# The gate product computed token by token from split state halves, with a fourth DMA transpose per tile

**Profiler page.** How to read it: one execution, slowest core, us unless ns; L and a number is a source line. 1 busy time by engine, 2 the same in 40 slices (tenths; PEclk the granted TensorE clock), 3 DMA queues, 4 the chain that set the end, 5 groups by cost and what they waited for, 6 DMA issues and landing times.

```text
span 1297.2 us, 24302 instructions
## 1 busy us (share of the span) xinstructions
PE 1244.0 (96%) x6648; PEld 631.7 (49%) x6769; DVE 1136.9 (88%) x2644; ACT 1042.2 (80%) x1846; POOL 1019.4 (79%) x2097
## 2 busy tenths in 40 slices
PE   3999999999999999999999999999999999999885
PEld 1445555555555555555555555555555555555442
DVE  6878989999998999999999899998999989998785
ACT  5657888888888888888888888888888888887776
POOL 1226888888888888888888888888888888888744
PEclk9999999999999999999999999999999999999998
DMA  8533455456556555655555555464564554434211
GB/s 250 132 100 77 97 128 130 107 116 139 124 131 134 123 107 122 135 130 126 139 119 102 130 127 138 119 135 116 111 136 119 138 127 99 102 89 94 64 45 65
DMA packets 363054, 153.20 MB, mean 118 GB/s; under 512 B 326684, under 2 KB 329128, under 8 KB 362920
## 3 DMA queue, kind: packets, MB, share of 16 engines
q1 hardware_dynamic: 360280, 148.50, 50.0%
q10 hardware_dynamic: 2640, 3.15, 0.7%
HBM read 38.08 MB, written 33.55 MB: 55 GB/s over the span
## 4 chain that ended last, share of the span: by engine, by line
PE 92%; issue 2%; ACT 2%; DMA 1%; DVE 1%; POOL 1%; SPq 0%; ACTq 0%; POOLq 0%; DVEq 0%
PE bankZ L1106 25%; PE bankG L1106 25%; PE bankH L1106 25%; PE bankF L1137 7%; PE bankY L1151 4%; PE bankK L1192 2%; PE bankK L1193 2%; DMA y<-in_W_zs 1%; DMA qT<-q 0%; ACT squares_out L669 0%; ACT squares_out L664 0%; DMA xT<-tT 0%; POOL rsqrt L474 0%; PE bankK L1189 0%; PE bankK L1188 0%
## 5 line engine op out<-in xcount | busy, mean ns | idle before, releaser
L1106 PE MATMUL bankZ<-xT,wz_hi 128*128 128x512 f16 x1024 | 305.7, 380 | 6.7 <-DMA xT<-tT 5.1
L1106 PE MATMUL bankH<-xT,wh_hi 128*128 128x512 f16 x1024 | 304.6, 379 | 0.0
L599 ACT ACTIVATE bankG<-bankG,raw_biases,inverse_scales 128x512 f32<-128x512 f32 x128 | 96.1, 751 | 150.1 <-PE bankG L1106 150.1
L1106 PE MATMUL bankG<-h_hi,wg_hi 128*128 128x512 f16 x512 | 194.1, 379 | 1.8 <-DVE h_lo L908 1.8
L1106 PE MATMUL bankZ<-xT,wz_lo 128*128 128x512 f16 x512 | 194.6, 380 | 0.0
L1106 PE MATMUL bankG<-h_hi,wg_lo 128*128 128x512 f16 x512 | 194.1, 379 | 0.0
L1106 PE MATMUL bankH<-xT,wh_lo 128*128 128x512 f16 x512 | 194.1, 379 | 0.0
L1106 PE MATMUL bankG<-h_lo,wg_hi 128*128 128x512 f16 x512 | 194.1, 379 | 0.0
L509 POOL TENSOR_SCALAR q<-q_plus_magic 128x512 bf16<-128x512 f32 x118 | 176.6, 1496 | 0.0
L1106 PEld LDWEIGHTS bankH<-xT,wh_hi 128*128 128x128 f16 x1024 | 100.1, 98 | 120.9 <-DVE h_scaled L997 0.5
L997 DVE TENSOR_TENSOR_SCAN h_scaled<-one_minus_z,h_scaled,bankH 128x512 f32<-128x512 f32 x120 | 152.1, 1267 | 0.6
(11 more groups left out here) (179 smaller groups left out, 2960.5 us busy)
## 6 DMA issues: line engine op xcount, KB each, us to landing
x_ring<-in_x SPq DMA_DIRECT2D x32, 1024.0 KB, 5.7
out_dram<-x_ring SPq DMA_DIRECT2D x128, 256.0 KB, 2.2
xT<-x_split SPq DMA_TRANSPOSE x124, 3.2
tT<-t_split SPq DMA_TRANSPOSE x118, 3.1
qT<-q SPq DMA_TRANSPOSE x118, 2.5
raw_g<-in_W_g SPq DMA_DIRECT2D x1, 1024.0 KB, 6.1
x_ring<-in_weight ACTq DMA_DIRECT2D x1, 1024.0 KB, 5.4
y<-in_W_zf ACTq DMA_DIRECT2D x1, 512.0 KB, 7.5
```

The source lines that it names most:

```text
L599: nc.scalar.activation(pG[:, :], pG[:, :], ACT.Sigmoid, bias=raw_b[:, 2, b:b + 1], scale=inv[:, 2:3]).then_inc(gate_ready, 1)
L1106: last = nc.tensor.matmul(ps[:, :], *operands[n], start=n == 0, stop=n == 3 * NB - 1)
```

**Old kernel.**

| what | value |
|---|---|
| time, median of 3 | 1299.6 us (1299.54 to 1299.84) |
| the profiled execution, its own time | 1299.3 us |
| its span in the profile | 1297.2 us |
| TensorE (PE) busy | 1244.0 us, 96% |
| VectorE (DVE) busy | 1136.9 us, 88% |
| ScalarE (ACT) busy | 1042.2 us, 80% |
| GpSimd (POOL) busy | 1019.4 us, 79% |
| queue q1 (x, out and the DMA transposes) | 148.50 MB, 50.0% of 16 engines |
| chain that ended last, by engine | PE 92%, issue 2%, ACT 2%, DMA 1%, DVE 1%, POOL 1% |
| stage 0 to 60 us (opening), PE busy | 37.96 us |
| stage 60 to 1160 us, PE busy | 1094.31 us |
| stage 1160 to 1220 us (last slots), PE busy | 59.48 us |
| stage 1220 to 1297 us (tail), PE, DVE, ACT, POOL busy | 52.21, 52.82, 56.21, 37.20 us |

**Reference program.**

```python
u = layernorm(x)
z_f, z_s = sigmoid(u @ W_zf + b_zf), sigmoid(u @ W_zs + b_zs)          # 256 columns each
v_f, v_s = u @ W_hf + b_hf, u @ W_hs + b_hs
h = scan over tokens of  h[t] = (1 - z[t]) * h[t-1] + z[t] * v[t]      # fast and slow halves, joined to 512
y = sigmoid(h @ W_g + b_g) * h
x = x + layernorm(y)

a = layernorm(x) @ Hadamard(512) / sqrt(512)
scale = max(|a|, per token) / 7;  q = clip(round(a / scale), -8, 7) * scale
x = x + layernorm(q @ ternary(weight).T)
```

**Change tried.**

- The gate product takes the two 16-bit halves of the state as the stationary operand, in blocks of 128 tokens, and W_g's halves as the moving one. Its output has tokens on the partitions. It writes two banks in turn, is cut into three pieces at different places of the slot, and has one pass more, which adds the bias: three partial bf16 rows of b_g against a matrix of ones. The rows are prepared on VectorE in slot 4; ScalarE's sigmoid has no bias any more.
- A fourth DMA transpose for each tile turns the state's two halves, 256 KB, and GpSimd adds them to the state in token layout (`state_joined`).
- y comes out in token layout, in SBUF, and is not transposed. Its statistics and the sum read SBUF where they read bank Y.
- The levels are narrowed by ScalarE instead of GpSimd, also in the last ten tiles, where TensorE transposed them before. The ffn product writes two banks in turn.
- The refill of the x ring goes tile by tile. Lags and orders of all engines are new; in the tail, `due` says which tiles each operation has reached.

```diff
-LX, LY, LT, LF = 5, -9, -10, -14
-
-
-XS, XN, XH, XL, XD = 6, 4, 4, 4, 4
-SC, SH, SL = 0, -1, -1
-G, GL, Y, YT, YS, T, TM, TV = -4, -4, -5, -8, -9, -9, -10, -10
-TN, TB, TW, TH, TL, TD = -10, -11, -11, -11, -11, -11
-HD, QM, QV, QC, QD = -12, -12, -12, -12, -13
-FF, FM, FA, FV, FN, SUM, OUT = -13, -14, -14, -14, -14, -14, -14
+LX, LY, LT, LF = 5, -7, -8, -12
+
+
+XS, XN, XH, XL, XD = 6, 5, 4, 4, 4
+SC, SH, SL, SD, SJ = -1, -1, -1, -1, -6
+G1, G2, G3, GL, Y, YS, T, TM, TV = -5, -6, -6, -6, -6, -6, -7, -8, -7
+TN, TB, TC, TW, TH, TL, TD = -8, -9, -9, -9, -9, -9, -10
+HD, QM, QL, QI, QV, QN, QD = -10, -10, -10, -10, -11, -11, -11
+FF, FM, FA, FV, FN, SUM, OUT = -12, -11, -12, -12, -12, -13, -13
+LATE = 10
...
+    def due(s, lag, late):
+
+        def reached(s):
+            if s < N:
+                return s + lag
+            return min(N - 1, s + late if late < lag else max(s + lag, min(s + late, 2 * s - N + 1 + lag)))
+
+        return range(max(reached(s - 1) + 1, N + lag), reached(s) + 1)
...
-        h_hi = sb("h_hi", [P, 2, NB, D], F16)
-        h_lo = sb("h_lo", [P, 2, NB, D], F16)
+        h16 = sb("h_split", [P, 2, NB, 2, D], F16)
+        hT = sb("hT", [P, 2, 2, NB, D], F16)
         b_blocks = sb("bias_blocks", [P, P], F32)
-        yb = sb("y", [P, 2, NB, D], F32)
+        g_bias = sb("gate_bias_rows", [P, D], BF16)
...
+        hj, yb = raw_g[:, 0, :], raw_g[:, 1:3, :]
         b_row = qv
+        g_row, g_piece = u1, tn[:, 0:D // 2].bitcast(BF16)
         had_f = fn[:, 0:P]
...
-            return pZ if f_tail(k) and (k - N - FF) % 2 == 0 else pF
+            return pT if k % 2 else pF
 
         def f_sum(k):
-            return y_sum[:, 2, :] if f_tail(k) and (k - N - FF) % 2 == 0 else y_sum[:, 1, :]
-
-        def y_bank(k):
-            return pH if y_tail(k) and (k - N - YT) % 2 == 0 else pY
+            return y_sum[:, 1 + k % 2, :]
+
+        def gate_bank(k):
+            return pY if k % 2 else pG
 
...
+            def refill(k):
+
+                step, c, i = k // BODY, k % BODY // NB, k % NB
+                sp.wait_ge(stored[i], step * (16 * B) + 16 * (c + 1))
+                if k >= 1:
+                    sp.wait_ge(x_more, k * 16)
+                sp.dma_start(ring[:, step % held, c, i, :], x_t[c, step + held, i, :, :]).then_inc(x_more, 16)
+
...
+            def state_transposed(k):
+
+                c, b = k % BODY // NB, k % NB
+                sp.wait_ge(h_lo_ready, k + 1)
+                if k >= 1:
+                    sp.wait_ge(hT_in, k * 16)
+                else:
+                    sp.wait_ge(weights, 2)
+                if k >= BODY:
+                    sp.wait_ge(hj_ready, chunk_end(k) - BODY)
+                dst = hT[:, c, :, :, b * P:(b + 1) * P].rearrange("p h i t -> p (h i) t")
+                sp.dma_start_transpose(dst, h16[:, c, b, :, :].rearrange("p h d -> p (h d)")).then_inc(hT_in, 16)
...
-            def levels_narrowed(k):
-                gp.wait_ge(qv_ready, k + 1)
-                if after(k, 1):
-                    gp.wait_ge(qT_in, k * 16)
-                gp.tensor_tensor(carrier[:, 4:5], magic[:, :], magic[:, :], ALU.mult)
-                gp.tensor_scalar(q16[:, :], qv[:, :], MAGIC, None, ALU.subtract).then_inc(q_ready, 1)
-
-            def slot(s, j):
+            def state_joined(k):
+
+                c, i = k % BODY // NB, k % NB
+                gp.wait_ge(hT_in, chunk_end(k) * 16)
+                if k >= 1:
+                    gp.wait_ge(y_ready, k)
+                else:
+                    gp.wait_ge(weights, 3)
+                gp.tensor_tensor(hj[:, :], hT[:, c, 0, i, :], hT[:, c, 1, i, :], ALU.add).then_inc(hj_ready, 1)
...
-            def gate_sigmoid(k, kj):
+            def gate_sigmoid(k):
                 act.wait_ge(g_ps, k + 1)
-                b = kj % NB
-                nc.scalar.activation(pG[:, :], pG[:, :], ACT.Sigmoid, bias=raw_b[:, 2, b:b + 1],
-                                     scale=inv[:, 2:3]).then_inc(gate_ready, 1)
...
+            def levels_narrowed(k):
+                act.wait_ge(qv_ready, k + 1)
+                if k >= 1:
+                    act.wait_ge(qT_in, k * 16)
+                nc.scalar.activation(q16[:, :], qv[:, :], ACT.Copy, bias=-MAGIC).then_inc(q_ready, 1)
...
+                if s == 4:
+                    ve_.wait_ge(got_grow, 16)
+                    link(v.tensor_scalar(g_row[:, :], g_row[:, :], power[:, 2:3], XSCALE * HSHIFT, ALU.mult, ALU.mult))
+                    link(v.tensor_scalar(g_row[:, :], g_row[:, :], power[:, 1:2], None, ALU.mult))
+                    for n in range(3):
+                        row = slice(n * P // NB, n * P // NB + 1)
+                        link(v.tensor_copy(g_piece, g_row[:, :]))
+                        v.tensor_copy(g_bias[row, :], g_piece[row, :]).then_inc(bias_rows, 1)
+                        if n < 2:
+                            link(v.tensor_tensor(g_row[:, :], g_row[:, :], g_piece, ALU.subtract))
...
-                ve_.wait_ge(yT_ps, k + 1)
-                ve_.wait_ge(mv_ready, b - STATS0 + 1)
-                v.bn_stats(st[:, 1, :], y_bank(k)[:, :]).then_inc(stat_y, 1)
-
-            def gated(k, kj):
-                c, b = kj // NB, kj % NB
+            def y_stats(k):
+                ve_.wait_ge(y_ready, k + 1)
+                if k - 1 - LY >= STATS0:
+                    ve_.wait_ge(mv_ready, k - 1 - LY - STATS0 + 1)
+                v.bn_stats(st[:, 1, :], yb[:, k % 2, :]).then_inc(stat_y, 1)
+
+            def gated(k):
                 ve_.wait_ge(gate_ready, k + 1)
-                if after(k, BODY):
-                    ve_.wait_ge(yT_ps, chunk_end(k, kj) - BODY)
-                v.scalar_tensor_tensor(yb[:, c, b, :], pG[:, :], y_scale[:, 0:1], hs[:, c, b, :],
+                ve_.wait_ge(hj_ready, k + 1)
...
+            def of_state(k):
+
+                rows_, halves = slice(k % NB * P, (k % NB + 1) * P), h16[:, k % BODY // NB, :, :, :]
+                return lambda b: ((halves[:, b, 0, rows_], wg_hi[:, b, :]), (halves[:, b, 0, rows_], wg_lo[:, b, :]),
+                                  (halves[:, b, 1, rows_], wg_hi[:, b, :]))
...
+            def gate_product(k, passes):
+                if passes.start == 0:
+                    pe.wait_ge(h_lo_ready, chunk_end(k))
+                    if k >= 2:
+                        pe.wait_ge(y_ready, k - 1)
+                    else:
+                        pe.wait_ge(weights, 3)
+                if passes.stop == 3 * NB + 1 and k == 0:
+                    pe.wait_ge(bias_rows, 3)
+                three(gate_bank(k), of_state(k), g_ps, passes, g_bias[:, :])
+
...
-            def slot(s, j):
-                z_product(s, j, slice(0, 4))
-                t_transposed(s, j)
-                z_product(s, j, slice(4, 8))
-                hadamard_product(s, j)
-                z_product(s, j, slice(8, 3 * NB))
-                h_product(s, j)
-                gate_product(s, j)
-                ffn(s + FF, (j + FF) % 2)
-                y_transposed(s + YT, (j + YT) % BODY)
...
+            def slot(s):
+                if active(s + FF):
+                    ffn(s + FF)
+                if active(s + G2):
+                    gate_product(s + G2, slice(4, 8))
+                if active(s + G3):
+                    gate_product(s + G3, slice(8, 3 * NB + 1))
+                if active(s):
+                    z_product(s, slice(0, 4))
+                if active(s + TW) and wide(s + TW):
+                    t_transposed(s + TW)
+                if active(s):
+                    z_product(s, slice(4, 8))
+                if active(s):
+                    z_product(s, slice(8, 3 * NB))
+                if active(s):
+                    h_product(s, slice(0, 4))
+                if active(s):
+                    h_product(s, slice(4, 8))
+                if active(s + HD):
+                    hadamard_product(s + HD)
+                if active(s):
+                    h_product(s, slice(8, 3 * NB))
+                if active(s + G1):
+                    gate_product(s + G1, slice(0, 4))
+
+            def tail(s):
...
+            def tail(s):
+                for k in due(s, G1, -6):
+                    gate_product(k, slice(0, 4))
+                for k in [k for k in due(s, TW, -10) if wide(k)]:
+                    t_transposed(k)
+                for k in due(s, G2, -6):
+                    gate_product(k, slice(4, 8))
+                for k in due(s, FF, -12):
+                    ffn(k)
+                for k in due(s, G3, -6):
+                    gate_product(k, slice(8, 3 * NB + 1))
+                for k in due(s, HD, -10):
+                    hadamard_product(k)
```

More of the change, by code:

```diff
@@ L294, in run @@
                     ahead(s)
-                (tail if s >= N else slot)(s, s % BODY)
+                (tail if s >= N else slot)(s)
         block = ctx.enter_context(nc.Block())
@@ L360, in levels_transposed, with stored_tile @@
```

(221 more changed lines are left out.)

490 lines of the change are left out of this document (153 added, 337 removed).

**Forecast.** TensorE was taken to bound the steady stretch, busy 517.16 of 520 us. The terms summed as 1299.6 - 28 + 4 = 1275.6, leaned down to 1274 us for the tail's earlier lags; range 1260 to 1291.

**Effect.** The edit saved 2.2% of the run time.

The kernel takes 1271.7 us (median of 4, 1269.86 to 1272.13) where the kernel before takes 1299.6 us: a ratio of 0.9782, 95% interval 0.9768 to 0.9796, or 27.9 us less. The profiled execution took 1271.36 us, its span is 1269.6 us.

What follows compares the result with a forecast made beforehand.

Steps and rivals of the forecast that it cites:

- The direction: Whole kernel: faster than before, with chances of 0.82 for faster, 0.05 for the same and 0.13 for slower.
- the main term: Steady slots: TensorE loses four y transposes and gains a bias pass, 9.51 to 9.29 us, 28 us less over 128 tiles.
- the opening: Slot 4: preparing the bias rows costs VectorE some 5 us, of which 2 us were charged to the kernel.
- the tail: After the last slot: transposes leave TensorE, levels pay DMA latency; nothing booked, only a lean to 1274 us for earlier lags.
- The other engines fit: Steady slot of 9.29 us: VectorE at 8.65 us, ScalarE 8.55 and GpSimd unchanged at 8.25 all keep up with TensorE.
- The 2 us booked for small stalls: Whole kernel: about 2 us expected lost to small stalls although all engines' work fits.
- The DMA engines: Steady slot: 256 KB more raises the DMA share from 0.54 to roughly 0.67; the transposed state has slots to spare.
- The strongest way to the other side: Steady slots: a loop across nearly full engines or slower transposes gives 9.6 us, about 1311 us; chance of slower 0.13.

**Why the prediction was right, and which terms missed.**

The prediction was 1274 us, range 1260 to 1291; measured were 1271.7 us. The direction and the main term held. Two smaller terms were mis-sized in opposite ways, the opening by 7 us and the tail by 11; that the total came within 2.3 us is partly luck.

**The main cause: TensorE's own work is the length of a slot.** The prediction took four transposes of y off TensorE (0.44 us a tile), added one pass for the bias (0.22 us) and forecast a slot of 9.29 us instead of 9.51. The changed kernel's slot is 9.30 us, with TensorE busy 500.00 of 500 us, and over the 114 slots between the scans of tiles 13 and 127 (VectorE scans once a tile) it saves 23.8 us of 1084.6. The 28 us were forecast for 128 slots; what the other 14 give lies in the opening and the tail and is not told apart there. Two runs show the cause from both sides. With the bias pass left out as well, the slot is 9.08 us and the kernel takes 1244.0 us. With three of the four transposes taken out of the kernel before, and nothing else changed, the slot is 9.19 us and the kernel takes 1261.2 us. The Trainium skill, "TensorE: Matmul & The Clock Gate", section "Back-to-back issue gap", gives 518 cycles of 2.4 GHz, about 216 ns, as the spacing of a pass of 512 columns at full clock taken by itself, and 131 ns for a sustained stream with weight loads. These traces agree with the first and not with the second: twelve passes with their weight loads take 2.59 us in the steady stretch, 216 ns each, and the measurement decides.

**The other engines fit: right, with one sum right by luck.** Forecast were 8.65 us of VectorE, 8.55 of ScalarE and 8.25 of GpSimd in a slot of 9.29; measured are 8.57, 8.40 and 8.15 us in 9.30. The narrowing was forecast at 0.62 us on ScalarE and measures 0.618. GpSimd was to gain and lose the same. Its addition was taken as twice the 256-element row, 1.44 us, and measures 1.154; a fixed part of some 0.3 us in each operation would explain that, if the 16-bit inputs cost the same, which no run separates. The small operation of 0.19 us that goes with the narrowing was left out, and three small operations on 4 columns, the power and two multiplications, take 2.30 us together where they took 1.89. These three nearly cancel. The Trainium skill, "GPSIMD Engine Reference", section "Elementwise — side-by-side cycle accounting", gives about 2.6 cycles an element for two inputs; for 512 elements at the 1.2 GHz of that page my estimate is 1.11 us, near the trace. For 256 elements the same estimate gives 0.55 us, where the trace has 0.73. The 2 us booked for small stalls did not occur: TensorE has no idle time in the steady stretch.

**The DMA engines: right in effect.** Their share was forecast at 0.67, by the bytes, and is 0.73, up from 0.54, so the fourth transpose keeps them busier than its bytes alone say. The transposed x halves land in a median of 3.5 us instead of 3.2, and TensorE waits for none of them in the steady stretch.

**The opening: too cheap by 7 us.** The bias rows' 5 us of VectorE were charged with 2 us, and nothing else was booked for the opening. It is 9.1 us longer: 2.3 us before the first scan and 6.8 from there to the scan of tile 13. Without the preparation of the rows the latter part is 3.9 us shorter, and the kernel takes 1268.4 us instead of 1271.7. So some 3 of the 5 us counted, since at that place TensorE waits for VectorE: it idled 2.99 us for the scan behind the rows. In the profiled execution its granted clock then was 0.50, the 1.2 GHz level, from 64 to 69 us, so that twelve passes took 5.30 us instead of 2.59. The Trainium skill, "TensorE: Matmul & The Clock Gate", section "Part 1: The HAM clock gate", says that idle time drops the array's clock to half and that sustained work brings it back; this trace agrees. But the drop did not come each time: a kernel that differs from the changed one only after the last slot had the same wait of 2.99 us, kept a clock of 1.00, and took 105.0 us from the first scan to that of tile 13, where the changed kernel took 106.1 and the one without the rows 102.2. The rows are thus worth 2.8 us at full clock, and the half clock added 1.2.

The prediction had no term for the rest. Between the first scan and that of tile 13 another 2.8 us remain without the rows: TensorE is busy 98.82 us instead of 97.70 and idle 3.4 us instead of 1.7. Before the first scan the first weights land after 12.1 us instead of 10.5, and the first z product takes 5.28 us instead of 4.24. With the load of b_g left out too they still land after 11.9 us, and the kernel takes 1266.9 us, which is not clear of 1268.4; so that load is not the cause, and the cause stays open. The start of the first scan varied by 3 us among the six kernels that begin alike.

**The tail: nothing booked, and 12.9 us gained.** From the last scan to the end it takes 67.4 us instead of 80.3. The prediction leaned on the earlier lags for under 2 us and expected the levels to pay a DMA's latency. The shorter lags do not bring the gain: with them, but with the steady orders and lags kept to the end, the tail takes 81.2 us and the kernel 1284.2. Nor is it the transposes of y: with three quarters of them gone from the kernel before, its tail still takes 79.8 us. It is the new order of work after the last slot, together with its catching up, in which an operation takes tiles earlier than its steady lag would: TensorE is busy all 30 us from 1202 to 1232 (26.60 of 33 us from 1217 to 1250 in the kernel before), and after the last scan it waits 1.1 us for transposed levels, where it waited 13.5 in the kernel before and 19.3 with the steady order. So the DMA's latency that the prediction expected to pay was almost wholly hidden. Of the 12.9 us, 6.7 are less busy time of TensorE and 6.2 less idle time. Which of the reordered operations does most was not tried.

The strongest way to the other side, a loop across full engines, did not occur in the change, but one can be made with a single misplaced operation: with the narrowing of the levels on GpSimd ahead of the ffn's mean, ScalarE and GpSimd waited for each other in turn, and the slot took 12.97 us and the kernel 1698.7, at a lower busy time of every engine.

**What to carry to other kernels.**

Where one engine has no idle time in the steady stretch, price a change there by that engine's own instructions, and use the other engines' busy shares only as a test of room: 94% on VectorE was still room here. Price the opening and the tail apart from it, since another engine is waited for in each: 5 us of setup on the engine that the opening waits for cost about 3 us, and the order and catching up of the work after the last slot were worth 1284.2 - 1271.7 = 12.5 us. When an operation moves to another engine, check what stands behind it in that engine's order and who waits for that.

**What the hardware showed.**

A wait of 2.99 us of TensorE in the opening was followed by 5 us at a granted clock of 0.50 in one trace, and twelve passes took 5.30 us instead of 2.59. In three others with the bias rows, after waits of 2.99, 2.98 and 2.42 us at the same place, the clock stayed at 1.00 (up to 70 us). So one trace does not show what such a wait costs.

On GpSimd the power operation on 4 columns took 1.04 us before and 1.48 us after, the multiplication two instructions later went from 0.65 to 0.20 us, and the next one from 0.21 to 0.62, with equal shapes. In the kernel with the narrowing on GpSimd the three took 1.04, 0.20 and 0.61 us. Some 0.4 us thus come and go at single instructions when the sequence changes, and why is not known.
